# Running both batches' first attention as one list of eight units, with smaller steps between the scores

**Profile.** The page is one execution under the profiler, slowest core; times in us unless marked ns, Lnnn a source line. Parts: engine busy times, 40 slices in busy tenths (PEclk is TensorE's granted clock), DMA queues, the critical chain, the costliest instruction groups (busy, mean ns, idle before and its releaser), DMA issues.

```text
span 1707.8 us, 26131 instructions
## 1 busy us (share of the span) xinstructions
PE 1549.5 (91%) x8910; PEld 1219.1 (71%) x8910; DVE 1070.1 (63%) x2877; ACT 878.4 (51%) x1902; POOL 77.8 (5%) x70
## 2 busy tenths in 40 slices
PE   3338999879999899999979999999999989998998
PEld 3235555555554688888868888888888877887887
DVE  7966666347665254344678888888888854333333
ACT  5522666524666322333237777777777763332322
POOL 3330000010000010000310000000000000000000
PEclk9555999977999899999989999999999999999999
DMA  6440000000000310000000000000000031000000
GB/s 224 163 200 1 2 1 2 1 2 1 1 2 1 134 31 1 0 0 0 0 13 1 1 1 1 1 1 1 1 2 1 1 149 50 1 13 14 1 13 13
DMA packets 19966, 44.59 MB, mean 26 GB/s; under 512 B 7552, under 2 KB 17408, under 8 KB 18304
## 3 DMA queue, kind: packets, MB, share of 16 engines
q1 hardware_dynamic: 19840, 42.96, 6.8%
HBM read 27.23 MB, written 15.73 MB: 25 GB/s over the span
## 4 chain that ended last, share of the span: by engine, by line
PE 81%; DVE 11%; issue 4%; ACT 3%; POOL 0%; DVEq 0%; ACTq 0%; POOLq 0%
PE ps L1231 10%; PE ps L1233 10%; PE ps L1232 10%; PE ps L1468 6%; PE ps L1178 6%; PE ps L1494 5%; PE ps L1294 5%; PE ps L1310 4%; PE ps L1323 4%; PE ps L1388 4%; PE ps L1387 3%; PE ps L1385 3%; PE ps L1459 2%; DVE nmax L893 2%; PE ps L1457 2%
## 5 line engine op out<-in xcount | busy, mean ns | idle before, releaser
L893 DVE TENSOR_REDUCE nmax<-ps 128x1 f32<-128x512 f32 (+3 forms) x304 | 192.7, 660 | 102.3 <-PE ps L1297 69.0
L966 DVE TENSOR_TENSOR prod<-gel,ps 128x512 f32<-128x512 f32 x128 | 88.0, 687 | 216.4 <-PE ps L1233 214.9
L590 ACT ACTIVATE prob<-ps 128x1024 f32<-128x1024 f32 (+1 forms) x192 | 152.1, 812 | 98.1 <-PE ps L1313 69.2
L518 ACT ACTIVATE inh<-prod 128x512 fp32r<-128x512 f32 x128 | 80.8, 631 | 219.8 <-DVE prod L966 219.8
L1294 PE MATMUL ps<-kTa,qTa 128*128 128x512 f32 (+3 forms) x384 | 162.3, 471 | 8.8 <-DVE nmax L893 5.4
L619 ACT ACTIVATE gel<-ps 128x512 f32<-128x512 f32 x128 | 76.3, 596 | 164.5 <-PE ps L1233 164.3
L684 ACT ACTIVATE prb<-prb,nmb 128x192 f32<-128x192 f32 x256 | 113.3, 444 | 82.9 <-DVE nmb L1118 82.9
L969 DVE TENSOR_TENSOR inl<-prod,inh 128x512 fp32r<-128x512 f32 x128 | 92.4, 722 | 89.3 <-ACT inh L518 89.3
L1388 PE MATMUL ps<-wdh,inh 128*128 128x256 f32 x512 | 144.8, 283 | 0.0
L1387 PE MATMUL ps<-wdl,inh 128*128 128x256 f32 x512 | 144.8, 283 | 0.0
L1385 PE MATMUL ps<-wdh,inl 128*128 128x256 f32 x512 | 144.4, 282 | 0.0
(11 more groups left out here) (226 smaller groups left out, 3566.5 us busy)
## 6 DMA issues: line engine op xcount, KB each, us to landing
wb_keep<-wTs SPq DMA_DIRECT2D x1, 5120.0 KB, 18.9
wTb<-wb_keep SPq DMA_DIRECT2D x1, 5120.0 KB, 18.3
wqr<-L_attn_b_wq SPq DMA_DIRECT2D x1, 2048.0 KB, 11.3
wor<-L_attn_b_wo SPq DMA_DIRECT2D x1, 2048.0 KB, 14.2
X<-L_attn_a_x SPq DMA_DIRECT2D x1, 2048.0 KB, 10.3
wd_keep<-wdl SPq DMA_DIRECT2D x1, 2048.0 KB, 6.3
wd_keep<-wdh SPq DMA_DIRECT2D x1, 2048.0 KB, 10.8
wlow_keep<-wgl SPq DMA_DIRECT2D x1, 2048.0 KB, 15.2
```

Of the source, the lines that this page charges most:

```text
L590: act.activation(prob[:, step % 2, 2 * v:2 * v + 2, 0:w], ps[:, 3 + 2 * v:5 + 2 * v, 0:w], ACT.Exp)\
L893: dve.tensor_reduce(nmax[:, i, half, h0:h0 + nh], ps[:, 1 + n % 2, 0:nh * w].rearrange("p (h k) -> p h k", h=nh), AX.X, ALU.max, negate=Tr ...
```

**Old kernel.**

| What | Kernel before |
| --- | --- |
| median of three runs | 1706.41 us |
| the profiled execution, its span | 1709.61 us, 1707.8 us |
| busy over the span | PE 1549.5 us (91%), DVE 1070.1 (63%), ACT 878.4 (51%), POOL 77.8 (5%) |
| chain of work that ended last | PE 81%, DVE 11%, issue 4%, ACT 3% |
| 160 to 660 us: ACT exponent, 1024 columns (L590) | x96, 96.8 us, mean 1028 ns |
| 160 to 660 us: DVE `qpad` subtraction (L867) | x14, 9.1 us, mean 688 ns |
| granted clock, 160 to 170, 170 to 180, 390 to 400, 410 to 420 us | 0.52, 1.00, 0.50, 1.00 |
| PE busy in 10 us from 330, 340, 350, 360 us | 7.66, 5.24, 7.09, 5.25 us |
| POOL affine select of 128 fp32 columns (L419) | 293 ns |
| POOL fp32 tensor-tensor of 512 columns (L486) | 1302 ns |

**Computes.**

```python
q = (x @ Wq).reshape(Bsz, Tlen, H, D)      # x is the layer norm of the input, H = 16, D = 16
k = x @ Wk
v = x @ Wv
scores = jnp.einsum('bihd,bjd->bhij', q, k) / jnp.sqrt(jnp.float32(D))
scores = jnp.where(causal, scores, -jnp.inf)
attn = jax.nn.softmax(scores, axis=-1)
out = jnp.einsum('bhij,bjd->bihd', attn, v).reshape(Bsz, Tlen, C)
return out @ Wo + bo                       # added to the input
```

**Patch.** The two turns become one list of eight units, written out without a loop. The maxima of the unit after are spread by an estimate of cost between the scores of every unit but the last, across the border between the batches too. Layer-norm statistics (L), normalising (N), transposing and splitting (X), projections (Q), key padding (KP, K) and output projection (A, Y) of a batch are small steps of the same list; those of the second batch stand between the scores of units 1, 2 and 3, the output projection of the first between those of unit 4. Every step that needs a PSUM bank, other than S and V, takes one of banks 0 to 2 in turn. A padded query has 64 rows in place of 128 (high, high, low, and two for the maximum), and two heads share the 128 rows; the keys stand twice, once for each half, with zeros in the other half. So T and R together are 32 transposes and 8 copies for a unit in place of 40 transposes, 8 copies of 128 rows and 8 of 32 rows. M still multiplies 128 rows; S multiplies only the 64 rows of its head. The padding of the queries moves from VectorE to GpSimd. The mask of S is no longer a matmul: GpSimd sets the masked exponents to zero with an affine select before V. The bias is added in four steps for a batch. The low half of the up weights (`wul`) gives its place to the keys during attention and is loaded back when the first batch's scores are done; the whole low half of the down weights is loaded back in four parts before the feed-forward layer, in place of half of it.

```diff
+UNITS = B * QUADS
+LEAD = 1.0
+MOMENT_STEPS, BIAS_STEPS = 6, 4
...
+    def project(b):
+        items = []
+        for a in range(2):
+            items += [("L", b, a, k) for k in range(MOMENT_STEPS)] if b == 0 else []
+            items += [("N", b, a, 0), ("N", b, a, 1), ("X", b, a, 0), ("X", b, a, 1)] + [("Q", b, a, t) for t in range(CT)]
+        return items + [("KP", b), ("P", b * QUADS)] + [("B", b, k) for k in range(BIAS_STEPS)] + [("K", b, 0), ("K", b, 1)]
+
+    def maxima(u):
+        items = [("T", u, 0)] if u % QUADS == 0 else []
         for i in range(TB):
+            if i % 2 == 0 and i < TB - 2:
+                items.append(("T", u, i // 2 + 1))
+            units = [("M", u, n) for n, m in enumerate(MAXES) if m[0] == i]
+            if i == CT + 1 and u % QUADS == 0:
+                units.append(("P", u + 1))
+            if i == TB - 1 and u % QUADS < QUADS - 1:
+                units.insert(4, ("T", u + 1, 0))
             items += units
+            if i % CT == CT - 1:
+                items.append(("F", u, i // CT))
+        for n in range(2):
+            items.insert(items.index(("F", u, 0)) + 5 + n, ("R", u, 0, n))
         return items
 
+    def output(b, a):
+        return [("A", b, a, 0), ("A", b, a, 1)] + [("Y", b, a, t) for t in range(CT)]
...
+    for u in range(UNITS):
+        items = maxima(u + 1) if u + 1 < UNITS else []
+        turn = [("R", u, 1, 0), ("R", u, 1, 1)] + ([("P", u + 2)] if u % QUADS < QUADS - 2 else [])
+        if u == 0:
+            items = first[at:] + turn + items
+        beside = []
+        if u in (1, UNITS - 3):
+            beside = [("L", 1 if u == 1 else 2, a, k) for a in range(2) for k in range(MOMENT_STEPS)]
+        if u == 2:
+            beside = project(1)[:-2]
+        if u == QUADS - 1:
+            items = [("K", 1, 0), ("K", 1, 1)] + items
+        if u == QUADS:
+            beside = output(0, 0) + output(0, 1)
+        if u == UNITS - 1:
+            beside = [("N", 2, 0, 0), ("N", 2, 0, 1)]
+        n_beside = 0
+        total, done = sum(cost(i) for i in items), 0.0
         for n in range(EXPS):
             step, v = divmod(n, 2)
+            plan.append(("S", u, n))
+            if n == 2 and u:
+                plan.append(("O", u - 1, 1))
+            if u and n in (4, 5):
+                plan.append(turn.pop(0))
+                plan += turn if n == 5 else []
+            goal = LEAD + total * sum(times[:n + 1]) / sum(times)
+            while u == 0 and n == 2 * CT - 2 and turn[-1] in items:
+                done += cost(items[0])
+                plan.append(items.pop(0))
             while items and (done < goal - 1e-9 or n == EXPS - 1):
+                done += cost(items[0])
                 plan.append(items.pop(0))
+            while n_beside < len(beside) and n_beside < len(beside) * (n - 1) / (EXPS - 6):
+                plan.append(beside[n_beside])
+                n_beside += 1
             if v == 1 and step >= 1:
+                plan.append(("V", u, step - 1))
                 if step == CT:
+                    plan.append(("C", u, 0))
                 if step == CT + 2:
+                    plan.append(("O", u, 0))
+        assert n_beside == len(beside)
+        plan += [("V", u, STEPS - 1), ("C", u, 1)]
+    plan.append(("O", UNITS - 1, 1))
+    return plan + output(B - 1, 0) + output(B - 1, 1)
...
+def slots():
+
+    at = {}
+    for item in PLAN:
+        if item[0] in ("X", "Q", "K", "T", "R", "M", "O") or item[0] in "AY" and item[1] < B - 1:
+            at[item] = len(at) % 3
...
+                elif kind == "P":
+                    u, = args
+                    b, q = divmod(u, QUADS)
+                    if q < 2:
+                        pool.wait_ge(sem("qkv_ready"), (b + 1) * TB)
+                    if u >= 2:
+                        pool.wait_ge(sem("q_ready"), TURNED["R", u - 2, 1, 1])
+                    qs = qkv[:, b, :, q * 64:(q + 1) * 64].rearrange("p t (h d) -> p t h d", h=4)
+                    qp = qpad[:, u % 2, :, :, :]
+                    pool.tensor_copy(qp[:, :, :, 0:DA], qs).then_inc(sem("q_high"), 1)
+                    pool.tensor_copy(qp[:, :, :, DA:2 * DA], qs)
+                    pool.tensor_tensor(qp[:, :, :, 48:50], zero, zero, ALU.subtract)
+                    pool.wait_ge(sem("q_high"), u + 1)
+                    pool.tensor_tensor(qp[:, :, :, 32:48], qs, qp[:, :, :, 0:DA].bitcast(F32), ALU.subtract)\
+                        .then_inc(sem("q_pad"), 1)
+                elif item in MASKED:
+                    u, n = args
+                    step, v = divmod(n, 2)
+                    pool.wait_ge(sem("exp"), u * EXPS + n + 1)
+                    near = prob[:, step % 2, 2 * v:2 * v + 2, 0:P]
+                    pool.affine_select(out=near, in_=near, compare_op=ALU.is_ge, fill=0.0, base=0,
+                                       pattern=[[0, 2], [1, P]], channel_multiplier=-1).then_inc(sem("masked"), 1)
...
+            sp.wait_ge(sem("sT_mm"), QUADS * EXPS)
+            sp.dma_start(wul[:, :, :].rearrange("p a b -> p (a b)").bitcast(F32), wlow_keep[:, 1, :]).then_inc(sem("wul_back"), 16)
...
-                        for h in range(4):
-                            last = act.activation(qTa[0:32, q % 2, h, n * C:(n + 1) * C], TP[0][32 * h:32 * h + 32, :], ACT.Copy)
+                elif kind == "R":
+                    u, half, p = args
+                    act.wait_ge(sem("q_tp"), TURNED[item])
+                    copy(qTa[:, u % 2, p, half * C:(half + 1) * C], ps[:, SLOT[item], :], "q_ready")
...
+                    kk = qkv[:, b, :, E:E + DA]
+                    kp = kpad[:, :, :].rearrange("p t (c k) -> p t c k", c=2)
+                    for c in range(2):
+                        for blk in (0, 32):
+                            last = dve.tensor_scalar(kp[:, :, c, blk:blk + DA].bitcast(F32R), kk, 0.25, None, ALU.mult)
+                    for c in range(2):
+                        dve.scalar_tensor_tensor(out=kp[:, :, c, DA:2 * DA].bitcast(F32R), in0=kk, scalar=0.25,
+                                                 in1=kp[:, :, c, 0:DA], op0=ALU.mult, op1=ALU.subtract)
...
-                        src = qkv[:, tt, q * 64:(q + 1) * 64].rearrange("p t (h d) -> p t h d", h=4)
-                        dve.tensor_copy(qm[:, tt, :, 0:DA], src)
-                        if n == 1:
-                            ch.link(dve.tensor_tensor(nmax[:, tt, 0, :], nmax[:, tt, 0, :], nmax[:, tt, 1, :], ALU.min))
-                        ch.link(dve.tensor_copy(qm[:, tt, :, 16], nmax[:, tt, 0, :]))
-                        dve.tensor_tensor(qm[:, tt, :, 17], nmax[:, tt, 0, :], qm[:, tt, :, 16].bitcast(F32), ALU.subtract)\
-                           .then_inc(sem("m_pad"), 1)
+                    if half == 1:
+                        ch.link(dve.tensor_tensor(least, least, nmax[:, u % 2, tt, 1, :], ALU.min))
+                    ch.link(dve.tensor_copy(qpad[:, u % 2, tt, :, 48], least))
+                    dve.tensor_tensor(qpad[:, u % 2, tt, :, 49], least, qpad[:, u % 2, tt, :, 48].bitcast(F32), ALU.subtract)\
+                       .then_inc(sem("m_pad"), 1)
...
-                        for h in range(h0, h0 + nh):
-                            bk = ps[:, 1 + n % 2, (h - h0) * w:(h - h0 + 1) * w]
-                            diag = half * C + w == (i + 1) * P
-                            last = pe.matmul(bk, qTa[:, q % 2, h, i * P:(i + 1) * P], kTa[:, half * C:half * C + w],
-                                             start=True, stop=True)
-                            if diag:
-                                last = pe.matmul(bk[:, w - P:w], identb[:, :], causal[:, :],
-                                                 start=False, stop=True, skip_group_check=True)
-                        for h in range(2):
-                            bk = ps[:, 3 + 2 * v + h, 0:C - w0]
-                            last = pe.matmul(bk, kTa[:, j * P:(j + 1) * P], qTa[:, q % 2, 2 * v + h, cc * C + w0:(cc + 1) * C],
-                                             start=True, stop=True)
-                            if j >= CT * cc:
-                                last = pe.matmul(bk[:, 0:P], identb[:, :], causalT[:, :], start=False, stop=True,
-                                                 skip_group_check=True)
-                        last.then_inc(sem("sT_mm"), 1)
...
+            def bank(n, *after):
+                if n in free:
+                    pe.wait_ge(sem(free[n][0]), free[n][1])
+                free[n] = after
+                return ps[:, n, :]
...
+                    for k, p in enumerate(pairs):
+                        last = pe.matmul(o[:, k * w:(k + 1) * w], qTa[:, u % 2, p, i * P:(i + 1) * P],
+                                         kTa[u // QUADS][:, hh, half * C:half * C + w], start=True, stop=True)
+                    for k in range(len(pairs) if diag else 0):
```

(126 more changed lines are left out.)

464 lines of the change are left out of this document (231 added, 233 removed).

**Outcome.** Faster: a run takes 3.2% less time than it did.

The changed kernel takes 1650.18 us (median of four runs, 1648.4 to 1654.12), the kernel before 1706.46 us beside it: a ratio of 0.9675, 95% interval 0.9663 to 0.9687, or 56 us less. The forecast was 1616 us, 1590 to 1650: the right side, but only 56 of the 90 us.

What follows compares the result with a forecast made beforehand. TensorE set the pace before, VectorE was to bind after: 168 + 13 + 42 + six units of 36 + 16 + 24 + 17 make 496 us instead of about 587, 91 us less; 1616 us predicted, range 1590 to 1650.

Steps and rivals of the forecast that it cites:

- The border: Between batches: 303 to 425 us become one more interleaved unit with some 16 us of extra work.
- the price of a unit: Interleaved attention units: some 38 us each before the change, 36 us after.
- VectorE binds: Inside a changed unit: VectorE's reductions alone some 24 us, plus statistics and splits; 36 us taken for a unit.
- The overlap of two 64-row score matmuls: In a unit's scores: if two 64-row matmuls overlap, up to 4 us a unit more go.
- The mask matmuls: In the scores: 32 mask matmuls a unit leave, 256 in all or 18 us.
- The early start: First attention: 168 us to the list's start, 13 for half the first maxima, 42 for unit 0.
- The way to the other side: In each unit, GpSimd's padding queues before selects: serial chain of 56 us, about 1730 us total; slower given chance 0.05.

**Why the prediction was right in its side and wrong in its size.**

A unit is a group of four heads; its time runs from its first exponent to the first of the next, units 0 to 3 belong to the first batch and 4 to 7 to the second. A plain unit has neither projections nor an output projection beside it, and the border is what lay between unit 3's maxima and unit 4's scores. "Two banks" means that maxima and extra steps take turns on two PSUM banks with the transposes on another; "three banks" means that all of them take turns on three.

**The main cause of the gain is the joined list of small steps together with the third bank in turn; neither does it alone.** With the scores and their mask left as they were, the joined list took 1718.3 us on two banks and 1664.3 us on three (the kernel before, beside each: 1706.6 and 1705.3 us), and the old two-turn kernel with three banks took 1699.4 us. The changed kernel with two banks in turn, nothing else altered, took 1714.1 us against 1650.2 us. So some 42 of the 56 us are the joined list on three banks. Taking the score mask off TensorE gave 20 us more (1664.3 to 1644.0 us), and the 64-row scores took some 6 us back (1644.0 to 1650.2 us). The 42 us hold the fewer transposes and copies and GpSimd's padding as well; these were never run by themselves.

With three banks TensorE can be one more maximum ahead of VectorE. In the unit beside which the second batch's statistics run, its maxima waited 0.3 us for VectorE in place of 4.7 us, and the unit took 40.7 us in place of 46.1 us, both at full clock. Over the whole first attention two banks cost 66 us by the traces: 29 us of idle time of TensorE, and 37 us of busy time for the same matmuls, with a mean granted clock of 0.87 in place of 0.94. The forecast didn't mention the third bank; before the runs I held it worth some 2 us a unit, from the 2.4 us of waits in the kernel before. That price was that of the old list.

**The border was right in kind, and its extra work was undersized.** I said that joining the batches turns the stretch from 303 to 425 us into one more interleaved unit with 16 us of extra steps. Unit 3 with the border did fall from 105.4 to 43.0 us. But the units with the steps beside them took 56.2 and 51.3 us where a plain one takes 40.4 us: 29 us with the 2.6 us of the unit of the border, not 16. TensorE's own busy time in those two rose by 9.5 and 8.9 us, and in the first it also stood idle 8.2 us, in place of 2.2. One piece of that idle time is plain in the chain of waits after, where the key padding holds VectorE while maxima wait:

```profile
299.67 1.65 DVE kpad L982 x4
301.31 0.02 issue
301.34 0.70 DVE kpad L985 x2
302.04 1.21 DVE vpad L987
303.25 0.48 DVE nmax L995
```

With the batches apart again, everything else as changed, the kernel took 1673.4 us. So joining is worth some 23 of the 56 us on three banks; the three stretches that it alters give 22 us. The stretch between was 12 us shorter even apart (93.1 against 105.4 us).

**The step that failed is the price of a unit.** I took 38 us for an interleaved unit before, from stages placed by eye on windows of 10 us, and 36 us after, since "VectorE binds". Counted by exponents, a unit was 43.6 us and is 40.4 us on average. Six units at 4.4 us more than forecast are 27 us; with the 13 us of extra steps that is more than the whole miss of 34 us.

The unit fell by 3.2 us, even more than the 2 us forecast. The low price did its harm at the border: with units too short the first maxima were placed 18 us too late, in both batches, and so the border was taken as 122 us long (303 to 425 us), to become 52 us. It was 105.4 us and became 40.4 us and 29 us of extra work: 36 us saved in place of 70.

The parts of the price:
- The overlap of two 64-row score matmuls was entered as up to 4 us a unit. Their own time did fall, to 9.66 us against 11.94 us with all 128 rows, but maxima, their masks and the transposes around them took 2.2 us more (1.05, 0.37, and 0.77 for both kinds of transposes). From a mask through two 512-column scores to the next maximum it is 0.59 us either way. With scores over all 128 rows a plain unit took 40.9 us in place of 40.7 us, and the kernel 1644.0 us, 5 to 6 us less than as changed; in parts of the first and the last unit it had the full clock (granted 1.00 against 0.77 and 0.75). This part of the change gains nothing and is probably a small loss.
- VectorE doesn't bind: in a plain unit it is busy 25.6 us of 39.9 us (33.8 of 40.8 us with statistics beside it), TensorE 38.2 us. TensorE's stream of short matmuls sets the time, before and after.
- The mask matmuls were priced rightly: 18 us for all of them, and putting them back (with 128-row scores) cost 20 us. But only 1.2 us a unit of that is in a plain unit like 1 or 5; 7 us were in the unit with the projections, where the clock was also lower (0.94 against 1.00), and 4 us in the first feed-forward layer, where TensorE stops twice (2.1 and 1.5 us) beside three 16 KB packets on the queue for instructions, in place of none: a cost of where the instructions lie, as it seems, and not of the mask.

**The early start gave nothing.** I counted 168 us to the start of the list, 13 us for half of the first maxima and 42 us for unit 0, which puts unit 1 at 223 us, in place of 228 us by the same reckoning before. Both are too late by 6 and 13 us, and this hid a part of the miss. The first exponent came at 155.8 us in place of 172.0 us, but unit 0 took 60.9 us, and unit 1 began at 216.7 us against 215.3 us before. Half of the first maxima only moved into unit 0, and there the granted clock was 0.86.

**The way to the other side** was GpSimd's padding ahead of its selects. GpSimd is busy 9.1 us of a unit and TensorE waited 2.9 us for selects between 200 and 440 us: no danger. The real danger was unnamed: the same list on two banks is slower than the kernel before.

**What stays open**: why TensorE's clock differs between these kernels in the same stages. By the traces the first attention had 96 us at half clock before and 44 us after, and 116 us on two banks; up to half of such a difference is time (on two banks 72 us more at half clock came with 37 us more of busy time for the same matmuls). So by this estimate up to 26 of the 56 us come with the clock, and no run held it fixed. Open too: why the joined list on two banks needs 46 to 48 us for a plain unit where the old list on two banks needs 43.6 us (order and pace of the maxima differ, and none was run by itself).

**What to carry to other kernels.**

When small steps are put between the pieces of a pipeline, count the buffers between producer and consumer again: waits seen with the old order (2.4 us a unit) don't price the same buffers under the new one (64 us in all). Take a stage's length from a count of its own instructions, not from coarse windows, before a sum rests on it. And splitting the array for two small matmuls at once needs its price at both ends counted: single pairs among full-height matmuls gave 2.3 us a unit and took 2.2 us.

**What the runs showed of the hardware.**

- Behind a 128-column mask matmul a pair of 64-row matmuls started after 0.16 us, a matmul over all 128 rows after 0.04 us. The next full-height matmul started 0.43 us after a pair of 512 columns, and 0.23 us after a single full-height one of 512 columns (medians over three units). So two at once took as long as two in turn, 0.59 us, once both ends are counted.
- In single profiled executions the last unit had a mean granted clock of 0.74 to 1.00 with half-height scores and of 0.88 to 1.00 with full-height ones, with TensorE busy by the record 92 to 93% of the stretch at 0.75 as of that at 1.00. So neither the busy share nor the height of the scores by itself told the clock.
- From 130 us to the last unit's exponents, with the same 2,266 matmuls or so, TensorE was busy 384 us at a mean granted clock of 0.87 and 347 us at 0.94.
- TensorE stopped in the middle of a feed-forward layer for 2.1 and 1.5 us, waiting for nothing that the profile shows, beside three 16 KB packets on the queue for instructions (the joined kernel with the score mask as a matmul); in the kernel without this mask matmul neither stop nor packets are there.
- GpSimd's affine select of 256 fp32 columns took 408 ns, that of 128 columns 293 ns.
